# A vision tower on one core: every engine's queue of pieces put in another order by new piece lengths, spacings and a table of leads and delays

## The chip, the cores and the metric

The kernel runs on one core of a Trainium2 chip. The metric is the device time of one execution in microseconds (us), lower is better. TensorE (PE), VectorE (DVE), ScalarE (ACT), GpSimd (POOL) and SyncE (SP, which only issues transfers here) each work through a queue of their own, strictly in the order in which the program was written, and wait on semaphores for one another.

## The reference

Sixty-four images are cut into 64 patches each and embedded; with a class token an image is 65 tokens of 128 numbers. Four encoder layers follow, each with an attention whose eight heads are averaged, and then a mixture of 16 experts. All is fp32.

```python
tokens = einsum('bpi,hi->bph', patches, W) + b          # IN_D = 2352, HID = 128
h = concatenate([cls, tokens], 1) * pos_embed
x = layernorm(h)
for d in range(4):
    q, k = einsum('ble,fe->blf', x, Wqkv[d]) + bqkv[d]   # 8 heads of 16
    A = softmax(q k^T / 4).mean(heads)
    A = where(triu & (A != 0), -inf, A)
    x1 = _ln(_ln(x + softmax(A + pos) @ x, g1, bt1), g2, bt2)
    x = _ln(x1 + W2 relu(W1 x1 + b1) + b2, g3, bt3)
h = h + x
# experts: softmax gate, each expert takes its top 8 tokens of an image (k = 65 // 16 * 2),
# gelu MLP 128 -> 128 -> 128, weighted, added back at those tokens
out = h + moe(layernorm(h))
```

## The kernel before

The 64 images are 8 batches of 8 images: two rounds (`it`) of four streams (`h`). Below, batch b is `it * 4 + h`, and a unit is one batch in one layer; there are 32 units. A batch is four tiles of two images each (128 tokens) and a small fifth tile with the eight class tokens. One unit on its way through the engines, by the names in `STEPS`:

- `projq`, `projk`: the query and key projections (PE), drained by ACT; `keys`: the keys spread over heads, two eighths by ACT, the rest by POOL (`kX`).
- `soft0` to `soft3`, one for each tile: scores on PE into the one pair of banks `S`, the row maxima on DVE (`mx`), eight exponentials with sums on ACT (`P`). The next tile's scores wait until ACT has read the banks. `sum0` to `sum3`: reciprocal on DVE, then the multiplication on POOL (`P<-P,sm`); `head0` to `head3`: the sum over heads on DVE (`A<-P`).
- `cls1`, `cls2`, `clsv`, `cls3`: the same for the class tokens. `mix1` to `mix4`, `mixc`, `spread`: the second softmax (`U`, `EX`) and its product with the tokens.
- `norm1`, `norm1a`, `norm1b`, `nm2`, `norm2n`, `norm2`, then the MLP `ffn0a` to `ffn1b` and `out0`, `out1`, and `out`, `nm3`, `norm3n`, `norm3`: normalisations on DVE and ACT, their scales on POOL (`ffn`, `norm3`), `rs1` to `rs3` on ACT.

Ahead of its first unit a batch needs its patches: four tiles of four pieces `patch0` to `patch3` (38 matmuls a tile as the profile counts them) into the bank `pp`, and `init`. A batch's embedding is kept in one of five buffers until `moe1` has read it, so batch 5's patches end only after batch 0's `moe1`. After its fourth unit a batch goes through the experts, `moe1` to `moe9` with `gate`, `aff`, `oh`, `ohc`, `xin0`, `xin2`, `ohg`; the big tiles of that part exist once, so the batches pass it one after another.

The order of the pieces in each engine's queue is not written by hand. `STEPS` gives each piece an engine, an assumed length and what it waits for (`<` marks the unit before, `^` the layer before). `plan()` is a list scheduler: it takes, again and again, the piece that can start first by the assumed lengths, and among those that can start equally early the one with the smallest `due`. The due time of a piece is the unit's base, `it * ROUND + h * SKEW + l * LAYER` (patches: `FEED`), plus the length of the chain ahead of it in its unit, minus `LEAD` for the kinds in `FRONT`. The queues of all engines are written out from this plan, with a semaphore wait ahead of each piece that needs one. The results of PE go round five banks (`ring`, `RING = 5`): a piece may fill a bank only when the piece five fillings earlier was drained by the engine in `DRAIN`, and this too is fixed by the order. The three lines in which an order is chosen and used:

```python
            if best is None or (at, due[me]) < best[:2]:
                best = (at, due[me], me)
            for seg, it, h, l in schedule("pe"):
```

## Time and profile before

| | us |
|---|---|
| three runs | 1255.97, 1257.93, 1258.72 (median 1257.93) |
| the profiled execution | 1256.99 |
| its span in the trace | 1255.2 |
| PE busy | 1059.4 |
| DVE busy | 851.4 |
| ACT busy | 844.1 |
| POOL busy | 427.9 |

The span runs from the first to the last instruction; the time of an execution has 1.8 us more around it. Busy times are sums over the whole span. The page divides the span into 40 slices of 31 us, with one digit for each engine's busy share.

### The profile page before, as it was taken

How to read it: one execution, taken by the hardware profiler on the slowest of the kernel's cores; microseconds unless marked ns; L12 is line 12 of the kernel's file. 1: busy time of each engine (PE TensorE's matmuls, PEld its weight loads, DVE VectorE, ACT ScalarE, POOL GpSimd, SP SyncE). 2: the span in 40 equal slices, each digit the busy share in tenths (PEclk: the TensorE clock that was granted, in tenths of full speed). 3: DMA queues.
4: the chain of work that ended last, by engine and by line, in shares of the span. 5: the costliest groups of instructions: out<-in, count | busy, mean ns of one | idle time of the engine just before them, and what ended most of it. 6: DMA issues, size and time to landing. Idle time of an engine off the chain costs nothing.

```text
span 1255.2 us, 24000 instructions
## 1 busy us (share of the span) xinstructions
PE 1059.4 (84%) x7576; PEld 843.7 (67%) x7576; DVE 851.4 (68%) x3096; ACT 844.1 (67%) x3545; POOL 427.9 (34%) x403
## 2 busy tenths in 40 slices
PE   6999898887788787999999976687878797599998
PEld 5777776555666565878987854465656565477886
DVE  0376767878888888966554548777888787963221
ACT  0456586879899997656546276878899997543321
POOL 1122344435545554411122043335454544310000
PEclk9999998889999999999999987787999998796856
DMA  9743222100000000121111100000000000000000
GB/s 352 296 155 111 84 78 78 39 1 1 1 2 2 2 1 2 40 78 49 39 48 48 48 1 1 1 1 1 1 2 2 1 2 1 1 1 4 14 1 18
DMA packets 14003, 50.42 MB, mean 40 GB/s; under 512 B 1975, under 2 KB 8376, under 8 KB 9144
## 3 DMA queue, kind: packets, MB, share of 16 engines
q1 hardware_dynamic: 11960, 42.85, 9.6%
q10 hardware_dynamic: 1920, 6.05, 1.3%
q8 instruction: 63, 1.03, 0.3%
q14 instruction: 60, 0.49, 0.1%
HBM read 46.76 MB, written 2.13 MB: 39 GB/s over the span
## 4 chain that ended last, share of the span: by engine, by line
PE 45%; DVE 27%; ACT 21%; issue 4%; DMA 2%; POOL 1%; DVEq 0%; SPq 0%; ACTq 0%; POOLq 0%
ACT P L744 12%; PE ring L1341 8%; PE pp L1185 7%; DVE st L875 4%; DVE nn L1042 4%; PE ring L1329 3%; PE ring L1443 3%; DVE A L909 3%; PE ring L1432 3%; DVE nn L1050 3%; PE ring L1228 2%; DVE mx L935 2%; PE S L1245 2%; ACT hT L795 2%; PE ring L1421 2%
## 5 line engine op out<-in xcount | busy, mean ns | idle before, releaser
L744 ACT ACTIVATE P<-S,mx 128x65 f32<-128x65 f32 x1024 | 304.4, 323 | 54.6 <-DVE mx L935 53.6
L615 POOL TENSOR_TENSOR P<-P,sm 128x520 f32<-128x520 f32 x128 | 135.6, 1059 | 322.0 <-DVE sm L904 322.0
L744 ACT ACTIVATION_READ_ACCUMULATOR P<-S,mx 128x1 f32 x1024 | 219.8, 215 | 0.0
L1185 PE MATMUL pp<-wpm,pix 128*128 128x128 f32 x1152 | 154.4, 287 | 23.2 <-DMA pixr<-x_rest 13.3
L1341 PE MATMUL ring<-w2s,hT 128*128 128x128 f32 (+1 forms) x1280 | 165.2, 284 | 9.3 <-DVE LC L984 4.9
L1185 PEld LDWEIGHTS pp<-wpm,pix 128*128 128x128 f32 x1152 | 143.2, 199 | 35.9 <-issue 31.7
L1341 PEld LDWEIGHTS ring<-w2s,hT 128*128 128x128 f32 (+1 forms) x1280 | 147.9, 178 | 26.7 <-issue 17.1
L1329 PE MATMUL ring<-xT,w1s 128*128 128x264 f32 (+1 forms) x512 | 149.8, 420 | 7.1 <-ACT xT L677 2.2
L909 DVE TENSOR_REDUCE A<-P 128x65 f32<-128x520 f32 x128 | 137.6, 1075 | 13.8 <-POOL P L615 13.7
L1245 PE MATMUL S<-kX,qT 64*64 64x260 f32 x1024 | 91.0, 426 | 56.1 <-ACT P L744 47.0
L795 ACT ACTIVATE hT<-ring,vec 128x256 f32<-128x256 f32 (+1 forms) x256 | 109.2, 481 | 22.7 <-PE ring L1329 22.6
L1329 PEld LDWEIGHTS ring<-xT,w1s 128*128 128x128 f32 x512 | 96.7, 206 | 35.3 <-issue 17.5
L935 DVE TENSOR_REDUCE mx<-S 128x8 f32<-128x520 f32 x128 | 87.9, 686 | 30.4 <-PE S L1245 30.2
L693 ACT ACTIVATE rs<-mv,cst 128x5 f32<-128x5 f32 x112 | 34.1, 305 | 106.7 <-DVE mv L880 105.7
L1228 PE MATMUL ring<-xT,wq 128*128 128x256 f32 (+1 forms) x256 | 75.5, 441 | 22.5 <-ACT xT L677 20.7
L655 POOL TENSOR_TENSOR nn<-r,row 128x640 f32<-128x640 f32 x32 | 49.9, 1559 | 105.8 <-ACT r L683 81.1
L1245 PEld LDWEIGHTS S<-kX,qT 64*64 64x64 f32 x1024 | 28.1, 137 | 82.8 <-ACT P L744 61.4
L1228 PEld LDWEIGHTS ring<-xT,wq 128*128 128x128 f32 x256 | 50.9, 214 | 36.4 <-ACT xT L677 24.1
L875 DVE BATCH_NORM_STATS2 st<-r 128x6 f32<-128x128 f32 x360 | 74.8, 268 | 0.3
L649 POOL TENSOR_TENSOR xc<-xn,cst 8x516 f32<-8x516 f32 x32 | 34.3, 1072 | 118.4 <-PE ring L1303 65.8
L661 POOL TENSOR_TENSOR xn<-nn,row 128x640 f32<-128x640 f32 x32 | 50.1, 1565 | 59.6 <-ACT nn L683 59.3
L1042 DVE SCALAR_TENSOR_TENSOR nn<-r,mv,row 128x128 f32<-128x128 f32 x160 | 69.4, 497 | 0.0
(163 smaller groups left out, 2120.1 us busy)
## 6 DMA issues: line engine op xcount, KB each, us to landing
pix<-x_main SPq DMA_DIRECT2D x32, 1152.0 KB, 5.0
out<-nn SPq DMA_DIRECT2D x16, 128.0 KB
row<-rows ACTq DMA_DIRECT2D x1, 1536.0 KB, 9.6
wpm<-wp_main SPq DMA_DIRECT2D x1, 1152.0 KB
w1s<-w ACTq DMA_DIRECT2D x1, 1024.0 KB, 15.5
w2s<-w ACTq DMA_DIRECT2D x1, 1024.0 KB, 19.4
ew1s<-ew ACTq DMA_DIRECT2D x1, 1024.0 KB, 25.2
ew2s<-ew ACTq DMA_DIRECT2D x1, 1024.0 KB, 25.8
```

The costliest lines, as they stand in the source:

```text
L615: pool.tensor_tensor(P[g][:], P[g][:], sm[g][:].unsqueeze(2).broadcast_to([D, HEADS, SEQ]), ALU.mult).then_inc(p_mul.sem, 1)
L744: i = act.activation(P[g][:, k, :], S[:, k // 4, SEQ * (k % 4):SEQ * (k % 4 + 1)], ACT.Exp, bias=mx[g][:, k:k + 1], accum_out=sm[g][:, k:k ...
L795: act.activation(hT[h][:, f, cols(j)], ps[:, 0:width(j)], ACT.Relu, bias=v_(l, f"b1_{f}")).then_inc(J.drained, 1)
L875: ins = dve.bn_stats(st[h][:, s, :], source[:, s, 0:D])
L909: dve.tensor_reduce(A8[h][:, t, :], P[g][:].rearrange("p h k -> p k h"), X, ALU.add).then_inc(a_in.sem, 1)
L935: dve.tensor_reduce(m2, s4, X, ALU.max, negate=True).then_inc(s_max.sem, 1)
L1042: ins = dve.scalar_tensor_tensor(nn[h][:, s, :], r1[h][:, s, :], mv[h][:, s, 0:1], row_(l, "g1"), ALU.subtract, ALU.mult)
L1185: mm(pp[:, 0:D], pix[i][:, k, :], wpm[:, k, :], start=(k == 0), stop=False)
L1228: mm(ps[:, 0:width(j)], wq[:, l, "qk".index(what), :], xT[h][:, cols(j)], start=True, stop=True).then_inc(J.filled, 1)
L1245: ins = mm(S[PATCHES * a:PATCHES * (a + 1), b, 0:HROWS * SEQ], qT[h][half, PATCHES * i:PATCHES * (i + 1)], kX[h][half, i].rearrange("p h k ...
L1329: mm(ps[:, 0:width(j)], w1s[:, l, D * f:D * (f + 1)], zT[h][:, cols(j)], start=True, stop=True).then_inc(J.filled, 1)
L1341: ins = mm(ps[0:rows_, D * i:D * (i + 1)], hT[h][:, f, D * s:D * s + rows_], w2s[:, l, f, :], start=(f == 0), stop=(f == FF // D - 1))
```

## The change

It changes no computation, no buffer and no transfer. It changes what `plan()` is fed:

- some assumed lengths in `STEPS` (DVE maxima .75 to .65, `xin0` and `xin2` on PE 2.2 to 2.5, ACT's part of `moe6` 3.7 to 2.5, ACT's `ffn` pieces .9 to .8, and others);
- the spacing of the units: `SKEW` 24 to 43.5, `LAYER` 104 to 56, `ROUND` 371 to 560.3, `FEED` 440 to 418.2;
- `LEAD` and `FRONT` go; in their place `FIRST` holds, for every engine and kind of piece, a number added to the due time (from -1147 to 851).

Besides that, DVE's `heads` gets one wait ahead of `head0`, for its own `mix1` of the unit before, since the order no longer implies it by itself.

```diff
-    "soft0": "pe .65 | act.projq act.keys pool.keys <act.soft3; dve .75 | pe.soft0; act 2.4 | dve.soft0 <dve.head1",
+    "soft0": "pe .65 | act.projq act.keys pool.keys <act.soft3; dve 0.65 | pe.soft0; act 2.4 | dve.soft0 <dve.head1",
...
-SKEW, LAYER, ROUND, FEED = 24, 104, 371, 440
+SKEW, LAYER, ROUND, FEED = 43.5, 56.0, 560.3, 418.2
 HANDOVER = 0.15
-FRONT = ("projq", "projk", "keys", "soft0", "soft1", "soft2", "soft3", "sum0", "sum1", "sum2", "sum3", "head0", "head1",
-         "head2", "head3", "cls1")
-LEAD = 60
+FIRST = {
+    "pe": {
+        "cls1": -472, "cls2": 556, "cls3": 126, "ffn0a": -684, "ffn0b": 102, "ffn1a": 103, "ffn1b": 567, "gate": 25,
...
-        due[me] += depth(me) - (LEAD if me[1] in FRONT else 0)
+        due[me] += depth(me) + FIRST.get(me[0], {}).get(me[1], 0)
...
+                if t == 0:
+                    dve.wait_ge(u_in.sem, u_in.at(it, n, 0))
                 dve.wait_ge(p_mul.sem, p_mul.at(it, n, t + 1))
```

What this does to the queues is seen in three places. In the rows a number behind a tile's name is that of its buffer or stream: `xT2` is stream 2, `pix0` a pixel buffer, `r12` is `r1` of stream 2, and `ring3` bank 3 of the ring. A line number is that of the kernel in question (those of after are 27 to 29 higher).

**Place 1, PE in the middle of the program, before.** The first row is the end of `moe9` of batch 3, the last expert piece of the first round. Then come the second softmax of batch 6 (`EX`, `ET`) and the last patches (`pp`) of batch 7.

```order
L1473 MATMUL ring2<-moe,OHcG 8x128 x8
L1281 MATMUL ring3<-cst,EX 128x128 x4
L1286 MATMUL ring4<-cst,EXc 8x128
L1185 MATMUL pp<-wpm,pix0 128x128 x5
L1299 MATMUL ring0<-xc,EcT 128x258
L1303 MATMUL ring0<-xn2,ET 128x129 x2
L1185 MATMUL pp<-wpm,pix0 128x128 x5
L1299 MATMUL ring1<-xc,EcT 128x258
L1303 MATMUL ring1<-xn2,ET 128x129 x2
L1185 MATMUL pp<-wpm,pix0 128x128 x3
L1187 MATMUL pp<-wpr,pixr0 128x128
L1314 MATMUL ring2<-xn2,LC2 8x128 x4
```

The same place in the changed kernel: the fourth softmax of batch 7 (`S<-kX`), the projections of batch 4 for its layer 1 (`xT0,wq`), `moe7` of batch 3, `out0` of batch 5, `moe8`, the first scores of batch 4 in layer 1, and `moe9`.

```order
L1274 MATMUL S<-kX,qT 64x260 x4
L1302 MATMUL ring1<-cst,Ec 128x8
L1257 MATMUL ring2<-xT0,wq 128x256
L1257 MATMUL ring3<-xT0,wq 128x264
L1472 MATMUL ring4<-moe,ew2s 128x64 x8
L1472 MATMUL ring0<-moe,ew2s 128x64 x8
L1257 MATMUL ring1<-xT0,wq 128x256
L1257 MATMUL ring2<-xT0,wq 128x264
L1370 MATMUL ring3<-w2s,hT 128x128 x8
L1483 MATMUL ring4<-cst,big 128x128 x4
L1274 MATMUL S<-kX,qT 64x260 x4
L1502 MATMUL ring3<-moe,OHcG 8x128 x8
```

All of batch 7's patches, its first four softmaxes and the start of batch 4's layer 1 now stand ahead of the end of batch 3's experts; before, they stood behind it.

**Place 2, PE in layer 2 of the first round, from the fourth scores of batch 1 to the first scores of batch 2, before.** `xT2,wq` are the projections of batch 2 (`projq`, then `projk`), `xT3,w1s` the MLP of batch 3 in the layer before, `kP,qx` is `cls1`.

```order
L1206 MATMUL ring3<-cst,nn2 128x128
L1329 MATMUL ring4<-xT3,w1s 128x256
L1329 MATMUL ring0<-xT3,w1s 128x256
L1273 MATMUL ring1<-cst,Ec 128x8
L1228 MATMUL ring2<-xT2,wq 128x256
L1228 MATMUL ring3<-xT2,wq 128x264
L1228 MATMUL ring4<-xT2,wq 128x256
L1228 MATMUL ring0<-xT2,wq 128x264
L1329 MATMUL ring1<-xT3,w1s 128x264
L1329 MATMUL ring2<-xT3,w1s 128x264
L1258 MATMUL ring3<-kP,qx 64x65 x8
L1245 MATMUL S<-kX,qT 64x260 x4
```

The same stretch in the changed kernel, where `projk` stands first, `projq` behind the MLP of batch 3, and `out0` (`w2s,hT`) and the whole MLP ahead of the scores:

```order
L1257 MATMUL ring0<-xT2,wq 128x256
L1257 MATMUL ring1<-xT2,wq 128x264
L1358 MATMUL ring2<-xT3,w1s 128x264
L1358 MATMUL ring3<-xT3,w1s 128x264
L1295 MATMUL ring4<-Pc,cst 8x65
L1257 MATMUL ring0<-xT2,wq 128x256
L1257 MATMUL ring1<-xT2,wq 128x264
L1358 MATMUL ring2<-xT3,w1s 128x264
L1358 MATMUL ring3<-xT3,w1s 128x264
L1370 MATMUL ring4<-w2s,hT 128x128 x8
L1287 MATMUL ring0<-kP,qx 64x65 x8
L1274 MATMUL S<-kX,qT 64x260 x4
```

Between the first and the second scores there now stand `out1`, `mix2`, `cls3` and `norm2`; before, `ffn1b`, `out0` and `mix2`.

**Place 3, POOL in the same unit, before.** `P<-P` is the multiplication of a tile (third and fourth here), `kX` the keys of batch 2, `nn0<-r10` is `ffn` of batch 0.

```order
L615 TENSOR_TENSOR P2<-P2,sm2 128x520
L661 TENSOR_TENSOR xn2<-nn2,row 128x5x128
L663 TENSOR_TENSOR xn2<-xn2,row 128x5x128
L615 TENSOR_TENSOR P0<-P0,sm0 128x520
L633 TENSOR_TENSOR qx<-qT,cst 128x8x8
L627 TENSOR_SCALAR kX<-kP,cst 128x8x65 x2
L615 TENSOR_TENSOR P1<-P1,sm1 128x520
L655 TENSOR_TENSOR nn0<-r10,row 128x640
```

And in the changed kernel:

```order
L688 TENSOR_TENSOR xn2<-nn2,row 128x5x128
L690 TENSOR_TENSOR xn2<-xn2,row 128x5x128
L642 TENSOR_TENSOR P2<-P2,sm2 128x520
L654 TENSOR_SCALAR kX<-kP,cst 128x8x65 x2
L642 TENSOR_TENSOR P0<-P0,sm0 128x520
L660 TENSOR_TENSOR qx<-qT,cst 128x8x8
L682 TENSOR_TENSOR nn0<-r10,row 128x640
```

The keys have moved ahead of the fourth tile's multiplication, and `ffn` ahead of the next unit's first one.

## Rows read from the trace of the kernel before

**Rows 1.** The page: TensorE's granted clock in 40 slices, in tenths of full speed.

```profile
PEclk9999998889999999999999987787999998796856
```

**Rows 2.** Timeline, DVE: the maximum that opens a unit. Start, duration, instruction.

```profile
471.03 0.68 DVE L935 TENSOR_REDUCE mx<-S 128x8 f32<-128x520 f32 x1
```

**Rows 3.** Windows: us; busy (instructions) of PE, PEld, DVE, ACT, POOL; clock, DMA, GB/s.

```profile
295.80:471.00 175.20, 143.48 (x1063) 107.51 (x1062) 145.93 (x576) 163.37 (x734) 93.45 (x84) 0.96 0.01 1
471.00:525.70 54.70, 46.22 (x340) 38.16 (x339) 49.79 (x213) 37.97 (x150) 22.06 (x18) 0.94 0.00 1
525.70:579.00 53.30, 51.69 (x405) 43.89 (x406) 35.94 (x120) 32.66 (x127) 14.72 (x13) 1.00 0.26 92
579.00:677.40 98.40, 98.40 (x798) 83.89 (x798) 55.99 (x202) 55.59 (x178) 20.60 (x17) 1.00 0.14 46
677.40:733.90 56.50, 51.73 (x395) 42.80 (x394) 26.94 (x94) 28.86 (x112) 9.99 (x10) 0.97 0.08 27
733.90:755.70 21.80, 14.04 (x108) 9.80 (x108) 13.60 (x39) 16.83 (x84) 8.84 (x9) 0.92 0.00 1
755.70:945.70 190.00, 145.15 (x951) 103.45 (x952) 150.62 (x541) 154.75 (x707) 83.02 (x78) 0.84 0.00 1
945.70:1057.40 111.70, 91.42 (x664) 69.47 (x663) 91.30 (x352) 98.67 (x436) 56.40 (x50) 0.94 0.01 1
1057.40:1255.20 197.80, 167.33 (x999) 140.06 (x999) 92.78 (x299) 74.64 (x218) 23.45 (x17) 0.75 0.03 6
```

**Rows 4.** Windows: one unit's period in layer 3 of the first round.

```profile
425.20:450.00 24.80, 19.61 (x156) 14.71 (x152) 20.76 (x82) 23.30 (x106) 13.61 (x12) 1.00 0.01 1
```

**Rows 5.** Timeline, PE: `out1`, `norm2`, `ffn0b`, `out0`, and the two halves of `moe9`.

```profile
425.93 2.99 PE L1341 MATMUL ring<-w2s,hT 128*128 128x128 f32 x24 [0.27 <-ACT hT L795]
428.85 0.66 PE L1204 MATMUL ring<-cst,r 128*128 128x128 f32 x4
...
436.67 1.03 PE L1329 MATMUL ring<-xT,w1s 128*128 128x256 f32 x4
...
446.62 1.95 PE L1341 MATMUL ring<-w2s,hT 128*128 128x128 f32 x16
...
705.79 1.09 PE L1466 MATMUL ring<-moe,OHG 128*64 128x128 f32 x16
706.82 1.91 PE L1473 MATMUL ring<-moe,OHcG 128*8 128x128 f32 x16
```

**Rows 6.** Timelines, ACT, POOL and DVE, of the same period: keys, heads, second softmax.

```profile
425.55 1.28 ACT L683 ACTIVATE r<-nn,nm,rs 128x128 f32<-128x128 f32 x3
...
441.66 0.84 ACT L723 ACTIVATE kP<-ring,vec 128x256 f32<-128x256 f32 x2
...
442.84 2.04 POOL L627 TENSOR_SCALAR kX<-kP,cst 128x520 f32<-128x520 f32 x2 [0.69 <-ACT kP L727]
...
441.21 1.10 DVE L909 TENSOR_REDUCE A<-P 128x65 f32<-128x520 f32 x1
...
444.87 0.39 DVE L990 SCALAR_TENSOR_TENSOR U<-A,cst 128x260 f32<-128x260 f32 x1
...
446.10 0.84 ACT L771 ACTIVATE EX<-U 64x256 f32<-64x256 f32 x2 [0.57 <-DVE U L996]
...
447.36 0.30 ACT L744 ACTIVATE P<-S,mx 128x65 f32<-128x65 f32 x1
```

**Rows 7.** Timelines, DVE and POOL, around 124 us.

```profile
124.25 1.90 DVE L1063 SCALAR_TENSOR_TENSOR nm<-mv,rs 128x5 f32<-128x5 f32 x1
...
124.07 1.04 POOL L649 TENSOR_TENSOR xc<-xn,cst 8x516 f32<-8x516 f32 x1 [5.02 <-PE ring L1303]
125.08 1.05 POOL L615 TENSOR_TENSOR P<-P,sm 128x520 f32<-128x520 f32 x1
```

**Rows 8.** Timeline, PE, in the last experts: `moe6`, `oh`, `moe7`.

```profile
1164.24 3.79 PE L1432 MATMUL ring<-moe,ew1s 128*128 128x64 f32 x32
...
1171.84 1.97 PE L1383 MATMUL ring<-cst,moe 128*128 128x128 f32 x8 [1.41 <-DVE moe L1136]
1173.60 6.93 PE L1443 MATMUL ring<-moe,ew2s 128*128 128x64 f32 x32
```

More of the change, by code:

```diff
@@ L182 @@
        "store")
-SKEW, LAYER, ROUND, FEED = 24, 104, 371, 440
+SKEW, LAYER, ROUND, FEED = 43.5, 56.0, 560.3, 418.2
 HANDOVER = 0.15
-FRONT = ("projq", "projk", "keys", "soft0", "soft1", "soft2", "soft3", "sum0", "sum1", "sum2", "sum3", "head0", "head1",
-         "head2", "head3", "cls1")
-LEAD = 60
+FIRST = {
[7 rows of a table added]
+    },
+    "act": {
[5 rows of a table added]
+    },
+    "dve": {
[6 rows of a table added]
+    },
+    "pool": {
+        "cls1": -640, "clsx": -676, "ffn": -103, "keys": 203, "norm3": -176, "sum0": 336, "sum1": 8, "sum2": -63,
+        "sum3": 118,
+    },
+}
 def ring_jobs(seg, l):
```

56 rows, old and new, of tables (FIRST, STEPS) are left out of this document.

## The prediction, made before the changed kernel ran

> **What bounds the kernel now.** I read the page's slices first, and in the granted clock the reader sees two weak places, slices 24 to 28 and 33 to 40, at .5 to .8 [rows 1]. Busy shares over the whole span say little, since no engine is at its limit throughout. So I took the timeline of DVE and noted the first row maximum of each of the 32 units (the 16th of the 32, batch 3 in layer 3, is in [rows 2]); the stretches between such marks are the windows in [rows 3]. In them the kernel falls into five parts.
>
> - Up to 295.8 (nine units): embedding and the first layers.
> - 295.8 to 471.0: seven units in 175.2 us, 25.0 each. ACT is busy 163.4 of it. In one period of 24.80 ACT is busy 23.30, DVE 20.76 and PE 19.61 [rows 4]: ACT bounds these units, and only about 1.5 us of a period can be won from it.
> - 471.0 to 755.7: five units from start to start in 284.7 us, with the first four batches' experts and 11 tiles of patches among them. PE is busy 46.22 + 51.69 + 98.40 + 51.73 + 14.04 = 262.1 us [rows 3], so PE bounds this part; its 22.6 us of idle lie at both ends (8.5 in the first window, 4.8 and 7.8 in the last two).
> - 755.7 to 1057.4: eleven units in 190.0 + 111.7 = 301.7 us, 27.4 each, though nothing but the units is left to do. ACT is busy 154.75 + 98.67 = 253.4, 23.0 a unit. The same work took 25.0 a unit earlier. Here 4 us a unit are lost to the order.
> - 1057.4 to 1255.2: 197.8 us for the last unit and four batches' experts, one after another.
>
> **The change part by part.** No instruction is added but the wait in `heads`: it is for DVE's own `mix1` of the unit before, which stands ahead of it in the same queue, and 32 waits that are already met cost nothing beside DVE's 4 idle us a period [rows 4]. All else is order, so I price each part by what stands in the queues between the same marks.
>
> *Ramp and first steady part.* Up to the first scores of batch 0 in layer 2, PE's new queue holds the same patches and about 3 us more of other pieces. The period after that has the same pieces on every engine. I take +3 here, and 0 for the seven units, by the pass over the period below.
>
> *Middle (place 1).* I compared what stands in PE's queue between the first scores of batch 3, layer 3, and those of batch 4, layer 1. All 44 patch pieces and all expert pieces but one stay there. Thirteen pieces leave it, two to places ahead of the stretch and eleven behind it: five MLP pieces like `ffn0b`, two `out0`, two `out1`, three transposes like `norm2`, and `moe9` of batch 3. By [rows 5], less the .1 by which neighbours overlap (`out1` starts at 425.93 and `norm2` at 428.85): 5 x .9 + 2 x 1.8 + 2 x 2.9 + 3 x .7 + 3.0 = 19.0 us. PE bounds this part, so they count in full: 284.7 - 19.0 = 265.7. Of the idle 22.6, the 7.8 in the last window came because only some 12 us of PE work stood between the marks there; now it is 24, and scores of batch 4 stand between experts. I take 6 of it as gone: 260. Bounds: PE's busy time alone, 262.1 - 19.0 = 243; all idle kept and as much again as the first window's 8.5 lost by the experts' changed order, 274.
>
> *The eleven units after it (place 2).* The pieces that moved go here, where PE has 5 us to spare in each period [rows 4]. The eleven units now have one repeating pattern from the start, the same as in the first round. Before, the middle windows show 27.1 for seven of them (190.0) and 27.9 for the last four. What is the new pattern's period? ACT's own work is 23.3, and I followed it from one softmax to the next for where ACT must wait:
>
> 1. From the first tile's exponentials to the second's, PE has `out1` 2.9, `mix2` .8 and `norm2` .7 (both are five transposes) and the scores .7 in a row [rows 5], and a maximum of .7 follows [rows 2]; counted from the first tile's scores, whose maximum is under way beside `out1`, that makes 5.1 us with handovers. ACT has 2.35 (eight exponentials, the first in [rows 6]) and about 2.1 of small pieces to do, 4.4. The wait is .7.
> 2. To the third and the fourth tile ACT's own pieces are the longer ones: .1.
> 3. After the fourth, the chain is by [rows 6]: ACT's `projk` to the start of `kX` 1.18 (441.66 to 442.84), `kX` on POOL 2.04, the fourth tile's multiplication 1.05 which now stands behind it (place 3; [rows 7] has one of 1.05), DVE's head sum 1.10, `mix1` to ACT's `EX` 1.23 (444.87 to 446.10), `EX` and `cls1` to the next exponentials 1.26 (446.10 to 447.36), and `norm2n` 1.28, which now stands between these two. That is 9.14; instructions of one engine overlap by some .1 where they follow each other, so 8.9. ACT's own work there is 8.0 (23.3 less four times 2.35 and the 5.9 of the other gaps). The wait is .9.
>
> Together 23.35 + 1.7 = 25.05, what the old pattern has. Eleven periods are 275.6 us, 26 less than 301.7. Bounds: with no wait 23.3 each, 256; with 26.5 each, 291.
>
> One more wait can come in. [Rows 7] show that a DVE instruction of some .12 us took 1.90 and ended when two POOL instructions, 1.04 and 1.05 long, had ended. The new order puts `ffn` on POOL across the turn of the period, beside `cls2` on DVE. DVE has nothing else to do until `out1` arrives 2 us later, so I price this at 0; were `out1` held back too, until both parts of `ffn` ended, it would cost .9 a period. The Trainium skill, "SBUF — State Buffer", section "SBUF: two separate sides", says that a DVE instruction with two SBUF inputs and a GpSimd instruction that reads SBUF take a port pair by turns, each holding it for its whole instruction. That rule speaks against the change, and by it alone the period would be 25.05 plus one instruction of `ffn` wherever DVE has no idle time to cover it; the trace agrees that the wait exists.
>
> *The end.* PE's queue behind the last unit's first scores is about 4.6 us longer, with `out1` of batch 4 now behind them (2.99) [rows 5]. On the other side `moe7` now stands ahead of the next batch's `oh`, which fills the 1.41 us in which PE waited for DVE. After that idle time `moe7` took 6.93, where `moe6`, of the same size, had taken 3.79 [rows 8]: the granted clock in this part is .75 on average [rows 3], a mixture of 1.2 and 2.4 GHz. If one `moe7` of three keeps the high clock, that is 3 us back. I take 0, with -10 and +10 as bounds.
>
> **Sum.** 1256.99 for the profiled execution, +3 ramp, -24.7 middle (284.7 to 260), -26.1 for the eleven units, 0 end: 1209.2. The median of the three runs is .9 above the profiled one, so 1210.
>
> **The rivals.**
>
> *A. The middle does not get denser.* The four batches' experts share their tiles, and a chain through DVE and ACT could hold PE where patches used to fill. For it: `ohc` now stands some 35 us behind `oh`. Against it: in the window 579 to 677 PE had no idle at all with expert pieces and patches mixed [rows 3], and as many patches are there now. With the middle at 274 to 285 and the rest as above the time is 1224 to 1235.
>
> *B. Slower: the new period is longer.* The mechanism: DVE's `clsv` now stands behind `norm1b` and `sum3`, and it drains the bank that `out0` needs on PE; behind `out0` are `cls1` and the next unit's first scores. By my pass `clsv` ends 1 us before `out0` is held by ACT anyway. It counts from there on: each us more is one us a period, in 18 periods. The kernel is slower than before when the 47.8 us are used up, at 47.8 / 18 = 2.7 us more, a period of 27.7. At 28.5 the time is 1210 + 18 x 3.45 = 1272. For it: the old order also ran at 27 to 30 us in places. Against it: `clsv` would have to end 3.7 us later than by my pass, and DVE is busy only 20.76 of 24.80 in a period [rows 4].
>
> *C. Nothing.* A half of B together with A gives about 1257. There is no single reason for that.
>
> **How the numbers follow.** Forecast, 1190 to 1224: .60. A: .18. Steady period between 25.6 and 27.4 without A (1220 to 1252): .07. C: .04. B: .11. The range from 1191 to 1245 leaves out some .04 below, B and C above, and half of what reaches past 1245. Three runs differed by 2.8 us, so .2% (2.5 us) is about what can be told from no change. Faster by more than that .84, within it .04, slower .12.
>
> **What the changed profile would show.** The first maximum of batch 4 in layer 1 about 265 us after that of batch 3 in layer 3, with PE busy over 90% in between. From there eleven units in 270 to 281 us, with a period like the 25.0 of the first round. ACT busy 23.3 in a period, and the longest wait ahead of `EX` for DVE's `U`. POOL's `kX` right ahead of the fourth multiplication. The last part still near 198 us. I am wrong if the first steady part, from layer 2 to layer 3 of the first round, is not near 25 a unit, since the same pattern repeats in 18 of the periods; or if PE is idle for more than 30 us in the middle.

## The result: 0.916 of the time before, more than twice the gain that was forecast

The changed kernel takes 1148.2 us (median of four runs, 1144.7 to 1151.0) against 1256.95 for the kernel before in the same series (1243.0 to 1258.7): a ratio of 0.9156, 95% interval 0.9084 to 0.9227. The forecast was 1210, range 1191 to 1245. The direction was right, the size was not: 110.0 us between the two profiled executions where the sum had 47.8.

The profiled execution took 1147.0 us, its span is 1145.1. The page's granted clock, which answers to [rows 1]:

```profile
PEclk9999999899999999999999999999999999968679
```

TensorE (PE) now runs near full clock until the last five slices; the weak stretch in slices 24 to 28 is gone, the weak end is not. The windows between the same marks as in [rows 3], each from one unit's first row maximum to another's (us; busy time and instructions of PE, PEld, DVE, ACT, POOL; clock; DMA share; GB/s):

```profile
276.90:444.80 167.90, 141.08 (x1071) 102.93 (x1071) 150.36 (x579) 162.02 (x738) 90.32 (x84) 1.00 0.01 2
444.80:517.20 72.40, 66.57 (x496) 56.82 (x495) 60.90 (x251) 44.09 (x166) 26.12 (x21) 0.98 0.19 67
517.20:566.60 49.40, 49.40 (x411) 42.08 (x410) 30.69 (x102) 28.72 (x114) 8.90 (x9) 1.00 0.19 60
566.60:617.40 50.80, 50.51 (x409) 41.91 (x408) 36.18 (x130) 30.39 (x118) 11.26 (x11) 1.00 0.14 51
617.40:666.20 48.80, 48.32 (x374) 38.93 (x373) 29.31 (x97) 34.81 (x127) 13.03 (x12) 1.00 0.03 7
666.20:692.10 25.90, 25.54 (x211) 19.82 (x213) 19.49 (x60) 23.44 (x99) 8.93 (x9) 1.00 0.01 2
692.10:862.00 169.90, 143.56 (x1104) 105.30 (x1102) 150.56 (x574) 160.78 (x734) 87.11 (x82) 1.00 0.01 3
862.00:957.50 95.50, 80.28 (x611) 58.50 (x610) 86.32 (x331) 92.19 (x421) 51.56 (x48) 1.00 0.01 1
957.50:1145.10 187.60, 168.01 (x1031) 138.58 (x1029) 93.21 (x319) 78.53 (x227) 27.36 (x19) 0.81 0.03 7
```

| part | before, us | after, us | change | forecast |
|---|---|---|---|---|
| up to batch 0's scores in layer 2 | 295.8 | 276.9 | -18.9 | +3 |
| seven steady units | 175.2 | 167.9 | -7.3 | 0 |
| the middle | 284.7 | 247.3 | -37.4 | -24.7 |
| eleven steady units | 301.7 | 265.4 | -36.3 | -26.1 |
| last unit and last experts | 197.8 | 187.6 | -10.2 | 0 |

Every part came out better than its term in this execution. What ScalarE (ACT) waits for in the eleven units shows where their time went. The view of waits lists line, releaser, total, times and longest; before, from 755.7 to 1057.4:

```profile
ACT P L744 <- DVE mx L935: 17.9, 13, 2.9
ACT rs L693 <- DVE mv L880: 8.4, 12, 1.9
ACT EX L771 <- DVE U L996: 7.1, 7, 3.5
ACT qT L677 <- PE ring L1228: 4.8, 3, 2.7
ACT xT L677 <- PE ring L1204: 3.8, 3, 2.0
```

After, from 692.1 to 957.5:

```profile
ACT EX L798 <- DVE U L1025: 6.8, 11, 0.6
ACT ET L805 <- PE ring L1310: 3.2, 1, 3.2
ACT P L771 <- DVE mx L964: 0.3, 1, 0.3
```

Its busy time is the same (253.4 and 253.0 us); the time without work fell from 48.3 to 12.4 us, and what is left is mostly one wait of 0.6 us a unit ahead of `EX`. Unit by unit, the kernel before had five of these eleven at 24.2 to 25.1 us and six at 26.2 to 37.1; the changed kernel has one at 26.1 and ten at 23.4 to 24.4.

Run to run the changed kernel is less steady than these four runs say: in a later series the same kernel (a1 below) took 1142.0 to 1167.5 us with granted clocks of 0.962 to 0.940. In a1's profile the ramp, the seven and the eleven units took the same time as in the table (277.0, 167.9 and 265.5 us), but the middle took 261.0 us instead of 247.3. So the 62 us of the ramp and the steady units repeat, and of the middle's 37 us 24 do.

Each ratio below compares only the executions within 1.5% of a kernel's fastest, while the medians are over all executions, so the two do not match exactly for e3, e8, e9, e12, e13 and a1.

### The profile page after: what moved, and what is told of

The parts are those of the page before. It is cut to its first block, busy times and chain, and to the rows that moved or that the text cites. A ratio compares the mean times of both kernels' runs of the same rounds, so it can differ in the third digit from the quotient of the medians.

```text
span 1145.1 us, 24032 instructions
## 1 busy us (share of the span) xinstructions
PE 1017.1 (89%) x7576; PEld 806.9 (70%) x7576; DVE 835.0 (73%) x3096; ACT 834.9 (73%) x3545; POOL 421.0 (37%) x403
## 4 chain that ended last, share of the span: by engine, by line
PE 43%; DVE 28%; ACT 22%; issue 3%; DMA 2%; POOL 1%; DVEq 0%; SPq 0%; ACTq 0%; POOLq 0%
ACT P L771 12%; PE pp L1214 10%; DVE st L902 5%; DVE A L938 4%; PE ring L1358 4%; PE ring L1370 3%; PE ring L1472 3%; PE ring L1461 3%; PE S L1274 3%; DVE nn L1079 3%; DVE nn L1071 3%; DVE mx L964 2%; ACT nn L710 2%; ACT r L710 2%; PE ring L1257 2%
## 5 line engine op out<-in xcount | busy, mean ns | idle before, releaser
L771 ACT ACTIVATION_READ_ACCUMULATOR P<-S,mx 128x1 f32 x1024 | 225.7, 220 | 0.0
L1370 PE MATMUL ring<-w2s,hT 128*128 128x128 f32 (+1 forms) x1280 | 161.5, 279 | 2.8 <-DVE r L1106 2.8
L1370 PEld LDWEIGHTS ring<-w2s,hT 128*128 128x128 f32 (+1 forms) x1280 | 141.3, 173 | 25.9 <-issue 13.5
L1358 PE MATMUL ring<-xT,w1s 128*128 128x264 f32 (+1 forms) x512 | 141.1, 400 | 2.1 <-ACT xT L704 2.0
L822 ACT ACTIVATE hT<-ring,vec 128x256 f32<-128x256 f32 (+1 forms) x256 | 114.5, 526 | 15.0 <-PE ring L1358 14.8
L1274 PE MATMUL S<-kX,qT 64*64 64x260 f32 x1024 | 87.1, 411 | 25.1 <-ACT P L771 23.9
L1358 PEld LDWEIGHTS ring<-xT,w1s 128*128 128x128 f32 x512 | 93.5, 197 | 20.5 <-issue 5.5
L1257 PE MATMUL ring<-xT,wq 128*128 128x256 f32 (+1 forms) x256 | 72.1, 404 | 38.4 <-ACT kP L750 25.0
L964 DVE TENSOR_REDUCE mx<-S 128x8 f32<-128x520 f32 x128 | 88.5, 692 | 22.6 <-PE S L1274 21.2
L682 POOL TENSOR_TENSOR nn<-r,row 128x640 f32<-128x640 f32 x32 | 49.4, 1543 | 141.9 <-ACT r L710 141.9
L654 POOL TENSOR_SCALAR kX<-kP,cst 128x520 f32<-128x520 f32 x64 | 44.9, 714 | 105.4 <-ACT kP L754 105.4
L1257 PEld LDWEIGHTS ring<-xT,wq 128*128 128x128 f32 x256 | 41.9, 189 | 58.0 <-issue 32.8
## 6 DMA issues: line engine op xcount, KB each, us to landing
ew2s<-ew ACTq DMA_DIRECT2D x1, 1024.0 KB, 26.2
```

The lines of the kernel that those rows point to most:

```text
L771: i = act.activation(P[g][:, k, :], S[:, k // 4, SEQ * (k % 4):SEQ * (k % 4 + 1)], ACT.Exp, bias=mx[g][:, k:k + 1], accum_out=sm[g][:, k:k ...
L822: act.activation(hT[h][:, f, cols(j)], ps[:, 0:width(j)], ACT.Relu, bias=v_(l, f"b1_{f}")).then_inc(J.drained, 1)
L964: dve.tensor_reduce(m2, s4, X, ALU.max, negate=True).then_inc(s_max.sem, 1)
L1257: mm(ps[:, 0:width(j)], wq[:, l, "qk".index(what), :], xT[h][:, cols(j)], start=True, stop=True).then_inc(J.filled, 1)
L1274: ins = mm(S[PATCHES * a:PATCHES * (a + 1), b, 0:HROWS * SEQ], qT[h][half, PATCHES * i:PATCHES * (i + 1)], kX[h][half, i].rearrange("p h k ...
L1358: mm(ps[:, 0:width(j)], w1s[:, l, D * f:D * (f + 1)], zT[h][:, cols(j)], start=True, stop=True).then_inc(J.filled, 1)
```

## The experiments

Diffs are against the changed kernel, where nothing else is said. Times are medians; each ratio is against the kernel before in the same series. A "period" is the time from one unit's first row maximum to the next unit's.

### Parts of the change alone: lengths, lengths and spacings, table without lengths, table without spacings

In e1:

```diff
-SKEW, LAYER, ROUND, FEED = 43.5, 56.0, 560.3, 418.2
+SKEW, LAYER, ROUND, FEED = 24, 104, 371, 440
-        due[me] += depth(me) + FIRST.get(me[0], {}).get(me[1], 0)
+        due[me] += depth(me) - (LEAD if me[1] in FRONT else 0)
```

e2 is e1 with the new spacings; e3 is the changed kernel with all of `STEPS` as before; e4 is the changed kernel with the old spacings, the first two lines of this diff.

> The kernel before with one part of the change alone: the corrected piece lengths in STEPS (and the wait in heads), its own spacings and its own lead of 60 kept. Theory order (the gain is made by the leads and delays, which spare each engine the waits inside its queue, and by where the layers fall): the lengths by themselves repair little, between 1235 and 1262 us (0.985 to 1.00 of before), the eleven units from the fifth to the last round start stay near 27 us each. Rival lengths (a planner that knows how long the pieces take puts them where they fit, and that is most of the gain): 1150 to 1190 us.

> The corrected lengths and the new spacings (SKEW 43.5, LAYER 56.0, ROUND 560.3, FEED 418.2), with the old lead of 60 in place of the table of leads and delays. Theory order: the stretch in the middle gets denser only in part, since one stretch between two batches still holds 119 us of TensorE work, and the steady units keep the waits of before; 1190 to 1240 us. Rival spacings (where the layers and the second round fall is what fills the middle, and the table of leads adds nothing): 1148 to 1175 us. Rival that a lead of 60 with these spacings is a worse order than before's own: above 1262 us.

> The changed kernel with the old piece lengths: table of leads and delays and new spacings kept. The order that comes out is irregular, 20 to 28 us of TensorE work from one unit to the next. Theory order with a table that belongs to its lengths: each unit meets waits again, 1165 to 1210 us, and the steady units take 25 to 27 us instead of 24.0. Rival lengths don't matter (the table alone carries the gain): within 0.5% of the changed kernel, 1143 to 1154 us.

> The changed kernel with the old spacings 24, 104, 371, 440: table and lengths kept. Theory order in two parts: the steady units keep most of their gain (24 to 25 us each, 18 of them, about 44 us less than before in all), and the middle loses its own (back towards 285 us from 247); 1175 to 1200 us. Rival that everything hangs together, and the table with other spacings is as bad as none: 1230 us or more. Rival that the spacings do nothing: 1143 to 1155 us.

| kernel | us | ratio (95%) | seven units | middle | eleven units |
|---|---|---|---|---|---|
| before | 1258.2 | 1 | 175.2 | 284.7 | 301.7 |
| e1 lengths | 1336.7 | 1.062 (1.053 to 1.071) | 209.8 | 304.3 | 327.0 |
| e2 lengths, spacings | 1382.1 | 1.095 (1.087 to 1.104) | 225.9 | 298.5 | 342.8 |
| e3 table, spacings | 1292.2 | no interval | 198.9 | 274.9 | 317.8 |
| e4 table, lengths | 1304.4 | 1.035 (1.027 to 1.043) | 179.5 | 284.5 | 303.3 |
| the whole | 1148.2 | 0.916 (0.908 to 0.923) | 167.9 | 247.3 | 265.4 |

The last row is from the series of the result. The theory missed in all four: no part gives any of the gain, and each incomplete version is slower than the kernel before (e3's four executions took 1279.3 to 1309.7 us, those of the kernel before at most 1267.2). I had expected the parts to add up. In e2 the rival of a worse order (above 1262 us) holds, and in e4 the rival "everything hangs together"; e1 and e3 lie outside every range that was named. The new lengths alone made the kernel 6% slower (e1). The planner takes, step by step, the piece that can start first, so one changed number can reorder everything behind it. What counts is the order that comes out, and here lengths, spacings and table gave a good one only together.

### The order of the later units: the table rounded to tens

```diff
-        due[me] += depth(me) + FIRST.get(me[0], {}).get(me[1], 0)
+        due[me] += depth(me) + 10 * round(FIRST.get(me[0], {}).get(me[1], 0) / 10)
```

The kernel beside it, a1, is the changed kernel itself, for a measure in the same series.

> The changed kernel with every number of its table of leads and delays rounded to the nearest 10. The orders are the same up to the second round's first layer; behind it the changed kernel repeats one even order (23 us of TensorE work from each batch's first scores to the next), and this one goes 25, 24, 21, 25, 27, 19, 21, 25, 25, 22, 25, 26. Theory (the gain in the steady units is the evenness: each long gap costs its length and the short one behind it gives nothing back, since ScalarE needs 23 us in any case): the first round as in the unchanged kernel, the eleven units 285 to 305 us instead of 265, 1165 to 1195 us in all, series of the same clock. Rival (unevenness averages out, since units overlap): 263 to 270 us, no more than 0.5% off the unchanged kernel.

> The changed kernel itself, unchanged, as a measure beside the other runs of this series. One program gave 1144.7 to 1151.0 us; another that differs only by a copy on ScalarE gave 1141.9 to 1161.5 us with granted clocks of 0.962 to 0.946. Theory (the granted clock in dense stretches is not a matter of this order alone and varies from series to series; the extra work of the three kernels of the last series was priced against the wrong clock): 1140 to 1175 us, its steady units at 24.0 us whatever the clock of the middle and the tail. Rival (it is the same everywhere and the three kernels were slower by their extra work alone): 1144 to 1151 us.

e14: 1220.3 us, ratio 0.969 (0.963 to 0.975). a1: 1159.1 us, ratio 0.913 (0.903 to 0.923). The eleven units of both, a1 first:

```profile
705.90:971.40 265.50, 223.96 (x1711) 163.81 (x1712) 236.11 (x902) 253.00 (x1154) 138.78 (x130) 1.00 0.01 2
```

```profile
708.50:1015.90 307.40, 243.21 (x1730) 178.26 (x1731) 253.61 (x918) 260.55 (x1155) 147.49 (x132) 0.92 0.01 2
```

Up to 705.9 and 708.5 both ran nearly alike, with seven steady units of 24.0 us. Behind that the same pieces in an order that is uneven from unit to unit cost 42 us more, and are slower than in the kernel before (301.7). a1's 1159.1 us lie in its theory's range. The longest waits of ACT in that stretch of e14, 39.2 us together; a1 has three kinds, 10.4 us together:

```profile
ACT rs L720 <- DVE mv L907: 9.7, 9, 1.9
ACT P L771 <- DVE mx L964: 8.8, 14, 1.5
ACT ET L805 <- PE ring L1310: 4.8, 2, 3.2
ACT EX L798 <- DVE U L1025: 4.6, 6, 1.8
ACT kP L750 <- PE ring L1257: 4.4, 6, 1.3
ACT hT L822 <- PE ring L1358: 3.9, 8, 1.2
ACT nn L710 <- DVE nm L1092: 3.0, 2, 2.0
```

The theory's 285 to 305 was a little low for the eleven units, and so was its 1165 to 1195 in all; the last part took 203.1 us besides, where a1's took 188.1. That it is the unevenness which costs this is argued, not shown: in e14 each of the eleven intervals on PE has another order of pieces (18 to 23 of them), while the changed kernel repeats one order of 21, so the order inside a unit differs as well.

The granted clock of the stretch is 0.92 here and 1.00 in a1, so the clock is a rival. Single units speak against it as the main cause. The first row is a unit of e14, the others are two of the kernel before:

```profile
793.90:823.80 29.90, 24.92 (x199) 19.10 (x199) 24.00 (x98) 25.28 (x109) 13.18 (x13) 1.00 0.01 1
```

```profile
921.00:945.70 24.70, 21.03 (x152) 15.69 (x152) 20.72 (x84) 23.45 (x106) 12.96 (x12) 0.93 0.01 1
970.80:995.50 24.70, 18.97 (x149) 14.13 (x149) 20.72 (x83) 23.30 (x106) 13.61 (x12) 1.00 0.01 1
```

A unit of 29.9 us stands at full clock, and 24.7 us were reached at 0.93 as well as at 1.00. What the clock adds in units where it is lower still (0.64 in one of the kernel before) no run shows by itself.

### The step of the forecast that misread a wait: `out0` held until `ffn1b` is drained

```diff
                     for R in jobs(it, f"ffn{j}a", h, l, "h0", "h1") + jobs(it, f"ffn{j}b", h, l, "h2", "h3"):
                         pe.wait_ge(R.drained, R.nth)
+                    if j == 0:
+                        for R in jobs(it, "ffn1b", h, l, "h2", "h3"):
+                            pe.wait_ge(R.drained, R.nth)
```

> The changed kernel with one wait more per unit: out0 on TensorE also waits until ScalarE has drained ffn1b, as the working of the prediction took it to. If the prediction's period of 25.05 us came out too long by this misreading alone (out0, cls1 and the scores of the next unit's second tile about 1 us later, and ScalarE then idle between two exponentials), the steady units go from 24.0 to about 24.7 to 25.1 us, 18 of them and those of the first stretch, 15 to 30 us in all: 1163 to 1178 us. Rival (TensorE has the time, since the exponentials are further off than the pass had it): 24.0 us as before, 1145 to 1152 us, and the misreading was harmless; the 1.0 us then came from the durations taken from before (keys on GpSimd 2.04 against 1.38 us, norm1a 2.15 against 1.49).

1227.5 us, ratio 0.983 (0.976 to 0.989): 79 us above the changed kernel's 1148.2, and 75 above e6, which ran in the same series; 15 to 30 were expected. The seven and the eleven units took 190.8 and 298.4 us, together 56 more. The timeline of PE, the changed kernel first, then e5, both from the last MLP matmul of a unit to `out0` and `cls1`:

```profile
415.30 1.05 PE L1358 MATMUL ring<-xT,w1s 128*128 128x264 f32 x4
416.23 2.02 PE L1370 MATMUL ring<-w2s,hT 128*128 128x128 f32 x16
418.19 1.15 PE L1287 MATMUL ring<-kP,qx 128*64 128x65 f32 x16
```

```profile
361.24 1.05 PE L1358 MATMUL ring<-xT,w1s 128*128 128x264 f32 x4
364.26 3.33 PE L1373 MATMUL ring<-w2s,hT 128*128 128x128 f32 x16 [1.98 <-ACT hT L822]
```

`out0` idles 1.98 us for a drain that it doesn't need, and `cls1`, the next unit's scores and `out1` stand behind it. In such a period (342.5 to 369.6) ACT waits 1.6 us for `nm`, 0.8 for two maxima and 0.3 for PE's `mix2`, beside the 0.6 ahead of `EX`, which is the only wait that it has in the changed kernel. The period is 27.1 instead of 24.0.

### What a unit has to spare on each engine

e8 adds one ScalarE copy to each unit (in `keys`), e12 one VectorE sum (ahead of `mix1`), and e6 undoes place 3, in GpSimd's queue:

```diff
+                    act.activation(spare[:], c_("pos8"), ACT.Copy)
...
+                    dve.tensor_tensor(spare[:], ident.unsqueeze(1).broadcast_to([D, 2, D]),
+                                      ident.unsqueeze(1).broadcast_to([D, 2, D]), ALU.add)
...
+    if _q[_i][0] == "keys" and _q[_i + 1][0] == "sum3":
+        _q[_i], _q[_i + 1] = _q[_i + 1], _q[_i]
```

> The changed kernel with one ScalarE instruction more in each unit (a copy of 128 by 128, about 0.3 us, in keys; the output doesn't depend on it). Theory ScalarE bounds a steady unit (23.35 of 24.0 us): each of the 32 units takes about 0.3 us longer where ScalarE is the bound, 18 steady ones and those of the ramp, +5 to +9 us, 1153 to 1158 us. Rival (the chain through VectorE and TensorE sets the period and ScalarE's idle 0.6 us absorbs it): within 0.2%, 1146 to 1150 us.

> The changed kernel with one VectorE instruction more in each unit (a sum of 128 by 256, 0.25 to 0.35 us, ahead of mix1; the output doesn't depend on it), between the last head product and EX. One ScalarE instruction of 0.29 us per unit cost nothing in e8_act_more. Theory (the chain POOL product, head3, mix1, EX, of which ScalarE waits 0.62 us in each unit, closes the loop of a unit): each of the 23 to 32 units takes 0.3 us longer, 1154 to 1159 us. Rival (VectorE has waits of its own ahead of mix1 that take it up, and the loop closes elsewhere): 1146 to 1151 us.

> The changed kernel with one place of the change undone: on GpSimd the mask of keys stands again behind the product of the fourth tile (sum3), as before. Theory: head3 and mix1 come earlier by what keys takes (1.4 us) and the next unit's first scores later by the product's 1.1 us plus the wait for it; the only idle time of ScalarE that is left in a unit, 0.6 us ahead of EX, goes, and a new one ahead of the next unit's first exponential comes: period 24.0 us by -0.6 to +1.5 us, so 1138 to 1185 us, likeliest about 1160. Rival that GpSimd's order is without effect: 1145 to 1152 us.

e8: 1145.3 us, ratio 0.913 (0.908 to 0.918), eleven units in 265.4 us, as without it. Its eleven units:

```profile
688.60:954.00 265.40, 223.91 (x1711) 163.77 (x1710) 237.09 (x902) 254.52 (x1165) 138.70 (x130) 1.00 0.01 3
```

The rival holds: ACT's idle time took the copy up. The test was smaller than planned, though. A copy lasts 0.31 us, but instructions of one engine overlap, and ACT's busy time rose from 252.97 to 254.52 us, 0.14 a unit.

e12: a sum lasts 0.42 us, DVE's busy time rose by 0.28 a unit (236.9 to 240.0 us), and the eleven units took 267.5 us, 0.2 more each. Its time, 1184.0 us, ratio 0.935 (0.926 to 0.944), is far above both ranges, but its profile has a clock of 0.74 in the dense window of the middle and 0.73 in the last part, so it can't be laid to one instruction; by the period both theories are half right. e6: 1152.4 us, ratio 0.921 (0.917 to 0.925), in the theory's wide range and just outside the rival's; eleven units in 268.7 us and seven in 169.9. Putting `keys` ahead of the fourth product is worth 0.3 us a unit, not the point of the change.

e15 goes after the 0.6 us ahead of `EX`, by taking the fourth product from POOL to DVE:

```diff
+                if t == TILES - 1:
+                    dve.wait_ge(p_rec.sem, p_rec.at(it, n, t + 1))
+                    dve.tensor_tensor(P[g][:], P[g][:], sm[g][:].unsqueeze(2).broadcast_to([D, HEADS, SEQ]),
+                                      ALU.mult).then_inc(p_own.sem, 1)
+                    dve.wait_ge(p_own.sem, p_own.at(it, n))
```

> The changed kernel with the fourth tile's product P times 1/sum done on VectorE (ahead of head3) instead of GpSimd, where it stands behind the mask of keys and ends 1.3 us after its sum is there. Theory (the chain sum3, product, head3, mix1, EX holds ScalarE up by 0.62 us in a unit): VectorE takes about 0.8 us for it, EX comes 0.3 us earlier, 23.7 instead of 24.0 us a unit, 5 to 10 us less in all than the unchanged kernel in the same series. Rival (VectorE, 21.5 of 24.0 us busy, has no room, and what stands behind on it, the maxima of the next unit, comes late): 24.2 to 24.8 us a unit, 5 to 25 us more.

The product took 0.79 us on DVE (1.06 on POOL), and the eleven units 263.6 us where a1 had 265.5: 0.17 a unit. The sign is the theory's, the size below it. In all it took 1164.8 us (1154.9 to 1166.8), ratio 0.923 (0.915 to 0.930), beside a1's 1159.1: the whole time shows nothing of it, so I don't call it faster than the change.

### The clock: fill-in work, and 30 us more in the middle

e7 (on before) and e9 (on the changed kernel) add two matmuls of 128 by 128 ahead of each `soft` and six expert pieces from batch 7's first layer on; e13 has them ahead of the expert pieces only. e10 (on the changed kernel) and e11 (on before) add 32 matmuls to the piece `xin0` of each batch of the first round, 16 ahead of each of its two results.

```diff
+                if patched and (seg[:4] == "soft" or seg in ("oh", "moe7", "moe8", "moe9", "xin0", "gate")):
+                    for k in range(2):
+                        mm(pp[:, 0:D], ident, ident, start=True, stop=True)
...
+                        if it == 0 and t < 2:
+                            for k in range(16):
+                                mm(ps[:, 0:D], ident, ident, start=True, stop=True)
```

> The kernel before with 2 small extra matmuls ahead of each of the softmax scores and of six MoE pieces on TensorE in the last part (from batch 7's first layer on), which keep TensorE from standing idle so long. Theory order: the low granted clock of before (0.84 from 755 to 945 us, 0.75 in the last stretch) follows from its idle TensorE and costs little by itself, since ScalarE sets the pace of these units: no more than 8 us come back, 1249 to 1260 us. Rival clock: the clock is itself a large part of the 46 us that the change gains behind 755 us; with it restored the kernel takes 1215 to 1240 us.

> The changed kernel with the same 2 extra small matmuls ahead of the softmax scores and of six MoE pieces in the last part that the kernel before had in e7_before_warm. There the eleven units kept their time and the last stretch went from 197.8 to 183.1 us, with the granted clock there from 0.75 to 0.87. Theory (the last stretch is bound by TensorE's work at the granted clock, and the changed kernel's lower tail, 187.6 us at 0.81, is clock and not order): 187.6 falls to 174 to 182 us, 1134 to 1143 us in all, faster than both kernels. Rival (the changed kernel's last stretch is shorter by its order, and the clock gives it nothing more): 1146 to 1152 us.

> The changed kernel with 2 extra small matmuls ahead of six pieces of each of the last four MoE batches only (48 of 0.24 us, 11 us at most, none ahead of the softmax scores, where they cost 0.8 us a unit). Theory A (busy fill-in keeps the granted clock of the tail up, as it did in e7_before_warm: 0.75 to 0.87): the tail shorter than that of the unchanged kernel in the same series by 5 to 12 us. Theory B (the tail of the changed kernel is so full that the fill-in is only more work, as e9_after_warm had it: 202.4 us at 0.78): the tail longer by 3 to 12 us than in the same series' unchanged kernel.

e7: 1242.2 us, ratio 0.991 (0.987 to 0.996), between the two expectations. Its windows over the eleven units and over the last part:

```profile
753.60:1055.70 302.10, 251.18 (x1774) 189.21 (x1774) 245.32 (x889) 252.62 (x1142) 140.36 (x128) 0.90 0.01 1
1055.70:1238.80 183.10, 159.30 (x1109) 135.94 (x1107) 92.87 (x299) 74.08 (x218) 23.37 (x17) 0.87 0.03 7
```

The eleven units keep their 301.7 us (302.1), with 14.6 us more of PE work in them. The clock there rose only from 0.88 to 0.90, so this does not test what a full clock would give; with the single units shown under e14 it leaves the order as the main cause of the changed kernel's 36 us, and the clock's share open.

The last part took 183.1 us instead of 197.8 though it holds 110 instructions more. One profile of each kernel is not enough for this part, however. Two more last parts, with nothing added to them on PE and their order unchanged, are those of e11 (order of before) and of e8 (order of after):

```profile
1076.50:1264.60 188.10, 157.23 (x999) 130.91 (x999) 92.64 (x299) 74.49 (x217) 23.42 (x17) 0.80 0.03 6
```

```profile
954.00:1156.30 202.30, 182.70 (x1031) 152.29 (x1029) 93.32 (x320) 78.30 (x227) 27.35 (x19) 0.73 0.03 6
```

So the last part of before took 197.8 and 188.1 us with nothing added, and that of the changed kernel 187.6, 188.1 (a1) and 188.0 (e6), but also 202.3 (e8) and 203.3 (e12, at 0.73). Of e7's 14.7 us only 5 stand against e11's; that the work paid at all is seen in the whole times (1238.3 to 1248.6 us in six executions, 1247.7 to 1268.1 in nine of before).

On the changed kernel the same work did not help. e9: 1178.1 us, ratio 0.933 (0.925 to 0.941); its eleven units took 273.6 us, 24.9 each where it was 24.1, so PE is not free in them either. e13: 1163.1 us, ratio 0.916 (0.907 to 0.924), beside a1's 1159.1. Their last parts, 202.4 us at 0.78 and 197.7 at 0.80, lie within the 187.6 to 203.3 that the changed kernel shows without the work. e13's is 9.6 us longer than a1's for 13.4 us more of PE work, which is what theory B says, but it isn't shown by so little.

> The changed kernel with 32 extra matmuls of 128 by 128 in each of the four MoE batches of the middle (ahead of the gathers xin0 and xin1, 0.126 us each, 16 us in all; the output doesn't depend on them). Theory (TensorE's work fills the middle, 240 of its 247.3 us, so every us of work more is a us of time more): the middle 256 to 263 us, 1157 to 1165 us in all. Rival (waits of other engines still set it): less than 5 us more, 1147 to 1153 us.

> The kernel before with the same 32 extra matmuls in each of the four MoE batches of the middle, 16 us of TensorE work. Theory (its middle, 284.7 us, holds 40 us and more in which TensorE waits inside its queue, and these waits set it): only part of the 16 us shows, 3 to 11 us, 1259 to 1269 us. Rival (before was bound by TensorE's work as well, and the new order merely gave it less to do or a faster clock): the whole 16 us, 1270 to 1276 us.

I had mispriced the added matmuls. An x in these views counts two records for one such matmul, so 128 of them are 256 records and 30.5 us (e10's row of the group), not 16. The 0.126 was per record.

```profile
L1450 PE MATMUL ring<-cst 128*128 128x128 f32 x256 | 30.5, 277 | 0.3 <-ACT OHcT L855 0.3
```

e11: 1276.1 us (1266.4 to 1285.9); its middle is 314.4 us, 29.7 more than 284.7, so the whole work shows there, and the rival holds: the middle of before was bound by PE where the experts stand. The whole time of the profiled execution, 1266.4 us, is only 9.6 above the median of before, since its eleven units (295.8 us) and its last part (188.1) were shorter than in the first profile. e10: 1188.0 us, ratio 0.943 (0.938 to 0.948); its middle is 294.4 us, 47.1 more than 247.3 but 33.4 more than a1's 261.0, and 30.5 are the work. The rest is clock, which has nothing to do with the added work: a1 is the changed kernel itself. Its window from batch 4's first scores to batch 5's, and the low stretch inside it:

```profile
515.10:580.40 65.30, 65.30 (x411) 56.40 (x410) 31.12 (x101) 28.99 (x114) 8.90 (x9) 0.74 0.14 45
534.00:568.10 34.10, 34.10 (x153) 30.89 (x153) 16.52 (x44) 12.81 (x39) 2.44 (x3) 0.50 0.10 36
```

In the first profile of the change this window took 49.40 us, with the same 411 instructions and a clock of 1.00. PE is wholly busy in both. In a1 the clock was 1.2 GHz for 34.1 us and 2.4 GHz on both sides of them, and PE had been wholly busy for 18.9 us when it fell. The same window took 65.3 to 65.5 us in e5, e12, e13, e14 and e15, and 49.2 to 49.4 in e6, e8 and e9. Why an execution gets the one or the other stays open.

## Why the forecast was wrong, step by step

The sum missed by 62 us: 21.9 in the ramp, 17.5 through the period of the steady units (7.3 and 10.2), 12.7 in the middle and 10.2 at the end. The prediction's own sign of being wrong came true: the first steady units took 24.0 us each and not 25.

**What bounds each part.** For the middle it was right: PE bounds it (e11). For the steady units it is not what it said. ACT was named as the bound since it is busy 23.3 us of a period, but 0.14 us more on ACT cost nothing (e8), 0.28 more on DVE cost 0.2 (e12), the later product's removal won 0.17 (e15), and a wait of 2.0 us on PE cost 3.1 (e5). That points to a loop through several engines; no run shows which one closes it.

**Ramp and seven units, +3 and 0; measured -18.9 and -7.3.** The ramp's term is the step with the largest miss, 21.9 us. I compared only what stands in PE's queue and priced the stalls at nothing, though in the eleven units I did count the same kind of stall. All of it lies behind batch 3's first scores; the window from there took 140.0 us before and takes 119.6:

```profile
155.80:295.80 140.00, 117.26 (x834) 89.14 (x834) 108.99 (x373) 108.67 (x498) 57.78 (x55) 0.90 0.13 44
```

```profile
157.30:276.90 119.60, 105.69 (x806) 80.99 (x805) 99.30 (x357) 106.12 (x493) 55.33 (x53) 0.96 0.14 51
```

ACT is busy alike, 108.7 and 106.1; 31 us without work became 13.5. That is what the runs show in place of the +3. No run here undid the ramp alone, so that its stalls went for the same reason as those of the eleven units is argued, and PE's clock, 0.90 and then 0.96, is a second candidate.

**The pass over the period, 25.05; measured 24.0.** This one number gave the seven units, and through eleven periods 10.2 us of the second stretch. It failed in the reading of a wait: rival B says that `out0` "is held by ACT anyway". Of ACT's drains it waits for those of `ffn0a` and `ffn0b` alone. The trace of before showed that already: `out0` starts at 446.62 [rows 5], and ACT drains `ffn1b` only afterwards:

```profile
449.68 0.85 ACT L795 ACTIVATE hT<-ring,vec 128x264 f32<-128x264 f32 x2
```

Since `out0` isn't held, the next unit's first scores and `out1` behind it stand early. In the changed kernel PE is through with those scores well ahead of ACT, which starts on their exponentials at 422.06:

```profile
419.26 0.67 PE L1274 MATMUL S<-kX,qT 64*64 64x260 f32 x8
419.86 3.02 PE L1370 MATMUL ring<-w2s,hT 128*128 128x128 f32 x24
...
422.06 0.30 ACT L771 ACTIVATE P<-S,mx 128x65 f32<-128x65 f32 x1
```

`out1` is 2.2 us old by then, where point 1 of the pass let the exponentials follow one maximum, .7, after its start. So the wait of .7 in point 1 doesn't exist: the second tile's exponentials start 4.5 us after the first's, and in the list of ACT's waits only `EX` is left in every unit. The .9 of its point 3 was .6: `kX` took 1.38 us instead of the 2.04 that I had carried over. But made real, the false wait gives 27.1 and not 25.05 (e5), so the pass also had something too short; two errors partly hid each other, and the second is open.

**The middle, -24.7; measured -37.4.** The moved work was well sized: PE's busy time fell from 262.1 to 240.3, 21.8 us where I had 19.0. The idle was not: 22.6 to 7.0, of which I had taken 6 as gone. But this holds for the first profile. In a1 the same order took 261.0 us, 1.0 from the forecast's 260, and that agreement is luck: PE was busy 254.9 of them, with 6 us of idle where I had kept 16.6, and the low clock took about what I had left to idle time. A fall of the clock in a stretch where PE is wholly busy was priced nowhere. Rival A is out in both profiles: PE is 97 and 98% busy.

**The eleven units, -26.1; measured -36.3.** The mechanism, one repeating order in place of changing ones, fits: another, changing order costs 42 us there (e14). The size lacks only the period's 0.9 us, eleven times.

**The end, 0; measured -10.2,** at the bound of its range. The clock was .81 instead of .75 with the same busy time (168.0 and 167.3). Both orders show a spread of this size from one execution to the next, before 188.1 to 197.8 us and after 187.6 to 203.3, so the runs don't show that the change gained anything here, and what set the clock isn't settled.

**The DVE and POOL port.** I priced `ffn` beside `cls2` at nothing, and it cost nothing: a DVE instruction of `cls2` took 1.25 us (422.37 to 423.62) while an instruction of `ffn` ran on POOL until 423.54, against 0.22 a unit earlier, and ACT waited for nothing there. The rule that I cited, from the Trainium skill, "SBUF — State Buffer", section "SBUF: two separate sides", did bear on another place, where I used it for nothing. Timelines of before, a DVE instruction of two SBUF inputs beside `kX` on POOL (2.04 [rows 6]), and the one ahead beside POOL's product:

```profile
439.14 2.15 DVE L1042 SCALAR_TENSOR_TENSOR nn<-r,mv,row 128x128 f32<-128x128 f32 x5
...
442.24 1.38 DVE L1050 SCALAR_TENSOR_TENSOR nn<-nn,rs,row 128x128 f32<-128x128 f32 x5
...
439.30 1.06 POOL L615 TENSOR_TENSOR P<-P,sm 128x520 f32<-128x520 f32 x1 [0.52 <-DVE sm L904]
```

After, those two DVE instructions and `kX` meet each other no more, or by 0.3 us; now it is a small instruction of `clsv` that waits out the product:

```profile
410.70 1.49 DVE L1071 SCALAR_TENSOR_TENSOR nn<-r,mv,row 128x128 f32<-128x128 f32 x5
...
416.19 1.09 DVE L1001 TENSOR_TENSOR Vc<-Vc 8x65 f32<-8x65 f32 x1
...
414.81 1.38 POOL L654 TENSOR_SCALAR kX<-kP,cst 128x520 f32<-128x520 f32 x2 [3.82 <-ACT kP L754]
416.15 1.06 POOL L642 TENSOR_TENSOR P<-P,sm 128x520 f32<-128x520 f32 x1
```

Where two meet, one takes 0.66 us longer (2.15 and 1.49, 2.04 and 1.38), or 0.87 (the `clsv` instruction, 0.22 in e15 below); the trace agrees with the rule. A duration carried from the old order was a duration with its neighbour in it.

## What to carry to other kernels

When only orders change, price the idle time of every stretch, also of those whose work stays the same: the ramp, of which I priced only the work, held the largest miss. Read each wait of a followed chain from the code and check it against two start times in the trace, since one false wait of 2 us in a loop is worth 3 us a period. Don't take a planner's orders apart and expect the parts to add up: each incomplete version here was 3 to 10% slower than where it began, and rounding the table to tens gave back nearly two thirds of the gain (0.969 of before, where a1 had 0.913). And look at a part in more than one profile before its change is explained: the middle and the last part of one and the same order differed by 14 and 16 us.

## What the runs showed of the hardware

- PE wholly busy is not PE at full clock. The same 411 instructions took 49.4 us at 1.00 and 65.3 us at 0.74, in two executions of the same kernel; in the slower one the clock fell from 2.4 to 1.2 GHz for 34.1 us after 18.9 us in which PE was never idle. The changed kernel's times in the series of a1 spread by 2.2% (1142.0 to 1167.5 us), those of the kernel before by 1.2% (1249.5 to 1265.0).
- With extra work the clock of before's last part was 0.87 (183.1 us), without it 0.75 and 0.80 (197.8 and 188.1 us). In the changed kernel it was 0.73 to 0.81 without the work and 0.78 and 0.80 with it.
- The product of 128 by 520 with two inputs takes 1.06 us on GpSimd and 0.79 on VectorE, its mean in e15; an instruction of `clsv` on 8 by 65 took 1.09 us beside it, and 0.22 in e15, where the product had left GpSimd:

```profile
413.70 0.22 DVE L1009 TENSOR_TENSOR Vc<-Vc 8x65 f32<-8x65 f32 x1
```
